# A graph layer with experts: first stage reordered, attention rows by transfer, pacing fills by window parity

**Trace summary.** The page is one execution under the profiler, slowest core; times in us unless marked ns, Lnnn a source line. Parts: engine busy times, 40 slices in busy tenths (PEclk is TensorE's granted clock), DMA queues, the critical chain, the costliest instruction groups (busy, mean ns, idle before and its releaser), DMA issues.

```text
span 2307.9 us, 28834 instructions
## 1 busy us (share of the span) xinstructions
PE 1412.2 (61%) x6897; PEld 1099.3 (48%) x6897; DVE 1283.7 (56%) x2572; ACT 790.2 (34%) x2841; POOL 1328.3 (58%) x1702
## 2 busy tenths in 40 slices
PE   5999600456553666656564656666565556665687
PEld 2444300345453555545453545555454445555575
DVE  5450125665455573657464756656565646665682
ACT  3544202332332242334333333333333333333351
POOL 0435686864656565666667565666656666666500
PEclk9999855687776788778677777777777777777788
DMA  5558583332222222222223222222223332222300
GB/s 131 165 163 210 172 244 83 96 83 54 71 69 77 71 76 68 74 76 78 76 73 92 69 77 70 75 74 73 73 69 83 80 81 75 74 76 73 70 4 4
DMA packets 86548, 202.09 MB, mean 88 GB/s; under 512 B 32445, under 2 KB 44663, under 8 KB 82341
## 3 DMA queue, kind: packets, MB, share of 16 engines
q0 software_dynamic: 57552, 147.97, 24.3%
q10 hardware_dynamic: 9596, 33.95, 4.9%
q1 hardware_dynamic: 19201, 18.44, 2.9%
HBM read 160.14 MB, written 40.07 MB: 87 GB/s over the span
## 4 chain that ended last, share of the span: by engine, by line
PE 22%; another core or an unknown queue 22%; DVE 16%; ACT 13%; issue 12%; DMA 1%; DVEq 1%; ACTq 0%; POOL 0%; POOLq 0%
PE y_ps L1500 12%; ACT rows L1389 9%; PE hid_ps L1486 8%; ACT hT L1379 4%; DVE fold_ps L1066 2%; DVE rows L1062 2%; DVE er_hot L1019 2%; DVE rden L1051 1%; DMA b1t<-in_L_ffn_b_dram 1%; DVE score L1021 1%; DVE xo L1223 1%; PE gate_ps L1463 1%; DVE ex L1053 0%; DVE xo L1215 0%
## 5 line engine op out<-in xcount | busy, mean ns | idle before, releaser
L899 POOL DMA_INDIRECT rows<-table,idx_st x982 | 940.3, 958 | 278.7 <-issue 261.4
L1500 PE MATMUL y_ps<-w,hT 128*128 128x256 f32 (+1 forms) x1920 | 598.0, 471 | 646.8 <-ACT hT L1379 563.5
L1500 PEld LDWEIGHTS y_ps<-w,hT 128*128 128x128 f32 (+1 forms) x1920 | 429.2, 233 | 774.8 <-ACT hT L1379 603.1
L1486 PE MATMUL hid_ps<-zT,w 128*128 128x128 f32 (+1 forms) x3840 | 511.2, 295 | 23.9 <-issue 23.4
L1486 PEld LDWEIGHTS hid_ps<-zT,w 128*128 128x128 f32 x3840 | 496.7, 210 | 44.8 <-issue 40.3
L1379 ACT ACTIVATE hT<-hid_ps,b1t 128x128 f32<-128x128 f32 (+1 forms) x960 | 270.0, 365 | 686.7 <-remote 507.5
L1389 ACT ACTIVATE rows<-rows,ex 128x65 f32<-128x65 f32 x1320 | 325.8, 345 | 266.0 <-DVE ex L1053 236.9
L1223 DVE SCALAR_TENSOR_TENSOR xo<-y_ps,cw,xo 128x256 f32<-128x256 f32 (+1 forms) x240 | 116.0, 483 | 406.7 <-PE y_ps L1500 235.7
L1066 DVE TENSOR_TENSOR fold_ps<-rows,fold_ps 128x780 f32<-128x780 f32 (+1 forms) x348 | 326.3, 938 | 28.4 <-issue 4.5
L907 POOL DMA_INDIRECT out_dram<-xo,oid x30 | 30.1, 1003 | 518.3 <-DVE oid L1229 518.3
L579 PE MATMUL feat_ps<-wc,xnT 128*125 128x512 f32 x480 | 220.2, 603 | 0.5 <-ACT xnT L517 0.5
(11 more groups left out here) (197 smaller groups left out, 1013.5 us busy)
## 6 DMA issues: line engine op xcount, KB each, us to landing
table<-stage ACTq DMA_DIRECT2D x30, 924.0 KB
rows<-table,idx_st POOLq DMA_INDIRECT x982
w<-in_L_ffn_W_dram SPq DMA_DIRECT2D x16, 512.0 KB
node_row<-ranked SPq DMA_DIRECT2D x30, 132.0 KB
table<-stage ACTq DMA_DIRECT2D x30, 107.2 KB
x_all<-in_x_dram SPq DMA_DIRECT2D x2, 1120.0 KB
wc<-_L_gnn_conv_weights_dram ACTq DMA_DIRECT2D x2, 1024.0 KB, 9.3
x_all<-in_x_dram SPq DMA_DIRECT2D x2, 560.0 KB
```

Source lines behind the costliest of these rows:

```text
L899: q.indirect_dma_start(buf[:, k, :], None, table, bass.IndirectOffsetOnAxis(idx[:, col + k:col + k + 1], 0)).then_inc(landed, 16)
L1486: last = t.matmul(hid_ps[e % 2][:, m * P:m * P + n], w1[:, e, k, m * P:(m + 1) * P], zT[:, k, 0:n], start=(k == 0), stop=(k == KD - 1))
L1500: last = t.matmul(y_ps[p % 2][0:n, (e % 2) * D:(e % 2 + 1) * D], hT[e % 2][:, k, 0:n], w2[:, e, k, :], start=(k == 0), stop=(k == KH - 1))
```

**Old kernel.**

| what | value |
|---|---|
| median of 3 runs | 2303.42 us (2295.31 to 2304.75) |
| the profiled execution, its own time | 2309.62 us |
| its span | 2307.9 us |
| its mean granted TensorE clock | 0.779 |
| busy: TensorE, VectorE, ScalarE, GpSimd | 1412.2, 1283.7, 790.2, 1328.3 us |
| of the chain that ended last: TensorE, VectorE, ScalarE, issue | 22%, 16%, 13%, 12% |
| GpSimd's row gathers (L899), 982 of them | 940.3 us busy, 958 ns each |
| GpSimd's fills in the second stage (L926), 485 of them | 218.6 us busy, 451 ns each |

**Reference program.**

```python
def reference(x, src, dst, edge_type, ...):      # x 3750x256, 123750 edges sorted by dst
    xn = layernorm(x)
    feat = einsum('ni,rhid->rnhd', xn, conv_weights)   # 8 relations, 4 heads of 64
    e = leaky_relu(sum(feat[type, src] * attn_l[type]) + sum(feat[type, dst] * attn_r[type]), 0.2)
    alpha = segment_softmax(e, dst)
    x = x + segment_sum(alpha * feat[type, src], dst) + h_bias
    z = layernorm(x)
    cw = top-2 of softmax(z @ gate_w + gate_b)         # 8 experts, hidden 512
    return x + sum_e cw[:, e] * (gelu(z @ W1[e] + b1[e]) @ W2[e] + b2[e])
```

**Patch.** In the first stage the attention rows come into all partitions by two transfers instead of sixteen matmuls and copies; the first group of x has 3 tiles instead of 5, is loaded ahead of everything else, and its norms come first on VectorE; the copy of the first edges goes through two other PSUM banks; VectorE searches 18 node columns and ScalarE 13 (before 16 and 15); the chunk gathers start in two parts (columns 0 to 17, then the rest) and are awaited in six; the second half of the attention products comes after the first chunk request; the node scores of the first three tiles are taken together after the third. TensorE's small steps for the ranks are put after tiles 12, 23 and 24 instead of 13, 25 and 27. In the second stage the fills write a ring of 8 buffers and two edge buffers that alternate with the window's parity, and the waits on earlier fills come at other places. `hn` is written into `z`.

```diff
-    GROUPS = ((0, 5), (5, 10), (10, 20), (20, 30))
+    GROUPS = ((0, 3), (3, 10), (10, 20), (20, 30))
+    LANDED = (10, 18, 23, 27, 30, 31)
-    LAG = 2
+    TOGETHER = 3
-    AT_OFFS, AT_DEG, AT_NB = 13, 25, 27
+    AT_OFFS, AT_DEG, AT_NB = 12, 23, 24
-    JD0, JD = 6, 16
+    JD0, JD = 6, 18
...
+        def scores_behind(i):
+            return range(TOGETHER) if i == TOGETHER - 1 else range(i, i + 1) if i >= TOGETHER else range(0)
...
+            load_x(0)
             for a, b in parts:
                 sp.dma_start(dst_sb[a:b, :], dst_v[a:b, :]).then_inc(dst_in, 16)
-            for i, a in enumerate((attn_l, attn_r)):
-                sp.dma_start(attn_row[0:1, i * FEAT:(i + 1) * FEAT], a.rearrange("r h d -> (r h d)").unsqueeze(0)
-                             ).then_inc(attn_in, 16)
-            load_x(0)
+            sp.dma_start(attnb[:, 0, :], attn_l.rearrange("r h d -> (r h d)").partition_broadcast(P)).then_inc(attn_in[0], 16)
             load_x(1)
+            sp.dma_start(attnb[:, 1, :], attn_r.rearrange("r h d -> (r h d)").partition_broadcast(P)).then_inc(attn_in[1], 16)
...
-            pool.wait_ge(chunk_ok, 1)
             for j in range(J1):
+                if j in (0, JD):
+                    pool.wait_ge(chunk_ok, 1 if j == 0 else 2)
                 g.indirect_dma_start(dchunk[:, j, :], None, dst.rearrange("(c e) -> c e", e=SEARCH),
...
+            norms(0)
+            dve.wait_ge(dst_in, NP)
+            go(v.tensor_copy(firsts[:], dst_sb[:].rearrange("p (c e) -> p c e", e=SEARCH)[:, :, 0]))
...
             dve.wait_ge(first_ok, 2)
             seeks(0, JD0)
-            norms(0)
-
-            dve.wait_ge(bcast_free, 2 * FB)
+            norms(1)
             dve.wait_ge(conv_in, 16 * KD)
-            for lr in range(2):
...
+            attention(0)
             dve.sem_inc(wa_ok, 1)
-            norms(1)
-
             seeks(JD0, JD)
-            dve.wait_ge(sought, J1 - JD)
-            go(v.tensor_scalar(cnt[:, JD:J1], signs[:], 0.5, NF / 2, ALU.mult, ALU.add))
-            go(v.tensor_scalar(cnt[:], cnt[:], -1.0, 0.0, ALU.add, ALU.max))
-            v.tensor_copy(chunk_u[:], cnt[:]).then_inc(chunk_ok, 1)
+            go(v.tensor_scalar(cnt[:, 0:JD], cnt[:, 0:JD], -1.0, 0.0, ALU.add, ALU.max))
+            v.tensor_copy(chunk_u[:, 0:JD], cnt[:, 0:JD]).then_inc(chunk_ok, 1)
...
+            attention(1)
             norms(2)
+            dve.wait_ge(sought, J1 - JD)
...
+            v.tensor_copy(chunk_u[:, JD:J1], cnt[:, JD:J1]).then_inc(chunk_ok, 1)
...
-            seeks(JD, JD + 5)
             normalize(0)
             normalize(1)
             transposed(0)
-            for i in range(T + LAG):
-                if i < T:
-                    features(i)
-                if i >= LAG:
-                    scores(i - LAG)
-                seeks(JD + 5 + 2 * i, JD + 7 + 2 * i)
+            act.wait_ge(bcast_ok, 2)
+            a.copy(first_b[:, 0:BANK], off_ps[0:TN, :]).then_inc(first_ok, 1)
+            a.copy(first_b[:, BANK:NF], score_ps[0:TN, 0:NF - BANK]).then_inc(first_ok, 1)
+            act.wait_ge(node_ok, 1)
+            act.wait_ge(first_ok, 2)
+            for i in range(T):
+                features(i)
+                for k in scores_behind(i):
+                    scores(k)
+                seeks(JD + 2 * i, JD + 2 + 2 * i)
...
-            for i in range(2 * FB):
-                if i >= FB:
-                    pe.wait_ge(bcast_free, i - FB + 1)
-                m.matmul(feat_ps[i % FB][:], ones[0:1, 0:P], attn_row[0:1, i * BANK:(i + 1) * BANK], start=True,
-                         stop=True).then_inc(bcast_ok, 1)
...
-    spacer = sb("spacer", [P, SURE // 2, PAUSE], U8)
-    space_end = sb("space_end", [P, 1], U8)
+    EDGE, RING = 2, 8
+    space_edge = [sb(f"space_edge{i}", [P, EDGE, PAUSE], U8) for i in range(2)]
+    space_ring = sb("space_ring", [P, RING, PAUSE], U8)
+    space_end = [sb(f"space_end{i}", [P, 1], U8) for i in range(2)]
...
+            def spacing(n):
+
+                if n < EDGE or n >= EDGE + 2 * RING:
+                    return space_edge[par][:, n % EDGE, :]
+                return space_ring[:, (n - EDGE) % RING, :]
...
-            after(pool, spaced, w * 3)
+            if not isinstance(w, int) or w >= 2:
+                fills((w - 1) * 3)
             for k in range(SURE):
+                if k == 2 * EDGE and (not isinstance(w, int) or w >= 1):
+                    fills(w * 3)
...
-                        if k % (SURE // 2) == 0:
-                            pool.wait_ge(spaced, w * 3 + k // (SURE // 2) - 1)
-                            alone(pool, pool_passed)
+                        if k in (SURE, SURE + SURE // 2 - 2 * EDGE):
+                            fills(w * 3 + (1 if k == SURE else 2))
                         spaced_gather(k)
                         more(k + 1)
```

More of the change, by code:

```diff
@@ L210, in phase1 @@
         dchunk = t("dchunk", [TN, J1, SEARCH], I32)
-        attn_row = dchunk[0:1].rearrange("p j e -> p (j e)")[:, 0:2 * FEAT].bitcast(F32)
         spacer = dchunk[:].rearrange("p j e -> p (j e)")[:, 0:W * 70].bitcast(U8).rearrange("p (w e) -> p w e", w=W)
@@ L245, in phase1 @@
         x_in = [sem(f"x_in{g}") for g in range(len(GROUPS))]
-        dst_in, et_in, conv_in, attn_in, hb_in = (sem(n) for n in ("dst_in", "et_in", "conv_in", "attn_in", "hb_in"))
+        dst_in, et_in, conv_in = (sem(n) for n in ("dst_in", "et_in", "conv_in"))
+        attn_in = [sem(f"attn_in{i}") for i in range(2)]
         ident0, ident_ok, pool_const, pool_mask = (sem(n) for n in ("ident0", "ident_ok", "pool_const", "pool_mask"))
         ones_ok, cols_ok = sem("ones_ok"), sem("cols_ok")
-        bcast_ok, bcast_free = sem("bcast_ok"), sem("bcast_free")
+        bcast_ok = sem("bcast_ok")
         first_x_ok, first_ok = sem("first_x_ok"), sem("first_ok")
@@ L253, in phase1 @@
         wa_ok = sem("wa_ok")
-        chunk_ok, chunk_in = sem("chunk_ok"), [sem(f"chunk_in{g}") for g in range(3)]
+        chunk_ok, chunk_in = sem("chunk_ok"), [sem(f"chunk_in{g}") for g in range(len(LANDED))]
         bins_ok, offs_ok, rank_ok = sem("bins_ok"), sem("offs_ok"), sem("rank_ok")
@@ L272, in phase1, with landing_of @@
         NP = 16 * len(parts)
+        def landing_of(j):
+            return next(g for g, hi in enumerate(LANDED) if j < hi)
+        def scores_behind(i):
+            return range(TOGETHER) if i == TOGETHER - 1 else range(i, i + 1) if i >= TOGETHER else range(0)
         starts_at = {lo: i for i, (lo, hi) in enumerate(RANKED)}
@@ L333, in _ @@
                     g.memset(stage[i][:, :, h * HC + HD:h * HC + HD + 1], 1.0).then_inc(cols_ok, 1)
-            pool.wait_ge(chunk_ok, 1)
             for j in range(J1):
+                if j in (0, JD):
+                    pool.wait_ge(chunk_ok, 1 if j == 0 else 2)
                 g.indirect_dma_start(dchunk[:, j, :], None, dst.rearrange("(c e) -> c e", e=SEARCH),
                                      bass.IndirectOffsetOnAxis(chunk_u[:, j:j + 1], 0)
-                                     ).then_inc(chunk_in[min(j // 10, 2)], 16)
+                                     ).then_inc(chunk_in[landing_of(j)], 16)
             pool.wait_ge(rank_ok, 1)
@@ L371, in _ @@
             v.tensor_scalar(node_h[:], node_f[:], -0.5, None, ALU.add).then_inc(node_ok, 1)
[L372 to L376, removed]
             def norms(g):
@@ L397, in seeks, with attention @@
                                        accum_out=cnt[:, j:j + 1]))
-            dve.wait_ge(first_ok, 2)
-            seeks(0, JD0)
-            norms(0)
-            dve.wait_ge(bcast_free, 2 * FB)
-            dve.wait_ge(conv_in, 16 * KD)
-            for lr in range(2):
+            def attention(lr):
+                dve.wait_ge(attn_in[lr], 16)
                 for k in range(KD):
@@ L409, in _ @@
                                        scratch[:].rearrange("p (a d) -> p a d", d=HD), AX_X, ALU.add))
+            norms(0)
+            dve.wait_ge(dst_in, NP)
+            go(v.tensor_copy(firsts[:], dst_sb[:].rearrange("p (c e) -> p c e", e=SEARCH)[:, :, 0]))
+            dve.wait_ge(ident_ok, 1)
+            v.tensor_tensor(first_x[:], bc(firsts[:], 1, TN), bc(ident[0:TN, 0:TN], 2, CF), ALU.mult
+                            ).then_inc(first_x_ok, 1)
+            dve.wait_ge(first_ok, 2)
+            seeks(0, JD0)
+            norms(1)
+            dve.wait_ge(conv_in, 16 * KD)
+            attention(0)
             dve.sem_inc(wa_ok, 1)
-            norms(1)
             seeks(JD0, JD)
-            dve.wait_ge(sought, J1 - JD)
-            go(v.tensor_scalar(cnt[:, JD:J1], signs[:], 0.5, NF / 2, ALU.mult, ALU.add))
-            go(v.tensor_scalar(cnt[:], cnt[:], -1.0, 0.0, ALU.add, ALU.max))
-            v.tensor_copy(chunk_u[:], cnt[:]).then_inc(chunk_ok, 1)
+            go(v.tensor_scalar(cnt[:, 0:JD], cnt[:, 0:JD], -1.0, 0.0, ALU.add, ALU.max))
+            v.tensor_copy(chunk_u[:, 0:JD], cnt[:, 0:JD]).then_inc(chunk_ok, 1)
```

(52 more changed lines are left out.)

**Estimate beforehand.** In the first stage, TensorE's and GpSimd's paths run side by side to one barrier, so only shortening both counts. 2303.4 - 20 (first stage) - 2 (first windows) = about 2281 us, between 2264 and 2299.

**Effect.** New time over old: 1.0149, so slower.

The changed kernel takes 2335.49 us (median of 10 runs, 2314.77 to 2359.81), the kernel before 2295.74 us beside it (10 runs, 2292.88 to 2304.75): ratio 1.0149, 95% interval [1.0114, 1.0184]. One run of the changed kernel, 2359.81 us, fell in a slower state of the chip, and the ratio and its interval leave it out. The kernel is slower by 1.5%, where 1% faster was forecast.

What follows compares the result with a forecast made beforehand.

Steps and rivals of the forecast that it cites:

- The head of the first stage: TensorE's path: sixteen broadcast matmuls (13.99 us) and six searches (5.4 us) leave; products start at 22 us, stage ends near 264.
- GpSimd's path in the first stage: First 18 chunks' gathers start near 55 us instead of 85.00; path ends some 30 us earlier, no longer setting the barrier.
- the first half of the rival: First stage: the queues' extra load from broadcast transfers delays x, and TensorE halts for late ranks.
- The 20 us counted for the stage: First stage's gain on TensorE's path: its end moves from 284 to 264 us.
- the fourth: Second stage's fills: saved GpSimd waits return as waits for output rows; nothing counted beyond a microsecond or two in first windows.
- The rival: Late x halts TensorE; second stage loses about 1% through engine phase or clock; about 2316 us; slower given chance 0.07.

**Why the prediction was wrong.**

**The main cause.** The change took away a gap of about 0.9 us between two gathers at a window's start (the first gather waited 0.90 us for the last fill before; after, only 0.16 to 0.19 us lie there in most windows), and with it some 54 us. With that one wait put back and all else as changed, the kernel took 2282.61 us, against 2336.83 us for the change and 2310.35 us for the kernel before on the same chip. This was measured on that chip; on a slower one, where the kernel before takes 2406.74 us and the change was not run, the change with the wait put back took 2414.52 us, no faster than before.

**The head of the first stage was right.** It was said that products would start near 22 us instead of 41.3, with the sixteen broadcast matmuls and six searches out of their way, and that the stage would end near 264 us instead of 284. They started at 18.21 us and the second stage at 256.99 us, 27.1 us earlier; from the first product to the last it took 232.4 us, before 227.8. Alone this first stage ran at 0.984 of before on one chip and 0.992 on another.

**GpSimd's path in the first stage was right.** Its chunk gathers were to start near 55 us instead of 85.00 and its path to end some 30 us earlier and no longer set the barrier. They started at 51.88 us, the path ended at 244.4 instead of 272.8 us, and the last products ran until 250.6 us. TensorE was not halted for late ranks, the first half of the rival. The 20 us counted for the stage were too few: the last products ended 18.5 us earlier (269.1 us before), the barrier 27.1 us, about as much as GpSimd's path (28.4 us), which before had ended last.

**The step that failed is the fourth: the fills were counted as nothing.** It was argued that what GpSimd saves at the gap it waits later for the output rows, since it waited 14.5 us a window there. GpSimd did wait longer there (262.6 instead of 232.6 us in 16 windows), so its slack was read rightly. Wrong was the step from "GpSimd has slack" to "its gap is worth nothing": the gap was worth something to TensorE and ScalarE. Without it the gelu of expert 3, which waits for TensorE's hidden product, starts 43.1 us into a window instead of 39.9 us, and the rest of the window is as long as before (21.6 and 21.9 us). Those are means of 13 windows. Windows in which GpSimd pauses at that place for another reason hardly lose (gelu at 37.4 to 40.4 us, with the gap 36.1 to 40.6), the others do (45.5 to 49.8 us, with the gap 41.3 to 45.6); from the first window to the last it makes 64.2 us a window without the gap against 62.3 with it.

**The rival was right in side, by luck, and short in size (2316 us).** It had the second stage lose 1% through the phase of its engines or the clock; the stage lost 2.5% (51.6 of 2023.8 us) to the missing gap. The mean granted clock was 0.777 against 0.779 before. With the gap put back it was 0.784, without it 0.773, but what follows the gelu of expert 3, where TensorE has most to do, took no longer without the gap, so the clock did not make the windows longer. Neither does the earlier start or the new length of the first stage: with the old second stage behind the new first one they keep their pace (62.4 against 62.2 us). Nor is it `hn` in `z`: with a buffer of its own the kernel took 2340.90 us, as slow as the change.

**What stays open.** That the missing wait is the cause is shown on one chip; that any pause at that place serves as well is suggested by the windows that have one. What holds TensorE's signal back while the gathers follow each other closely is not shown: by the records the product was done 28 us before ScalarE could use it, and with the gap put back still 21 us. The Trainium skill ("Perfetto Trace Analysis", section "Tensor Engine Instruction") says that the end of a matmul in a profile is estimated, and that its semaphore is pushed only after PSUM, the memory of TensorE's results, has acknowledged every byte. The trace agrees as far as it goes: record end at 2149.48 us, gelu at 2177.87 us. In this window the signal was late rather than the matmul: the signal of the next eight matmuls, which stand behind it in TensorE's program and take 3.77 us by their records there and at least 1.89 us in other windows of this trace, is recorded at 2177.93 us, 0.09 us behind its own. Unless TensorE took them out of order, the hidden product had been done before them. How long before, and what held the signal, is not told. Nor was the gap's place settled: the kernel with it after the fourth gather ran only on the slower chip. Why the short gap did not help there, with expert 3's signal at 50.3 to 54.8 us in the windows that had it, is open too.

**What to carry to other kernels.**

An engine's idle time can be of use to another engine: before a wait is removed because its engine has slack, look at what the others do in and right behind that wait, in several windows, and not only at their mean: here some windows lost 7 us and others almost nothing. Where a stream of gathers is paced on purpose, count its gaps as part of the design, and after a change compare not only the engine that was sped up but the time from a window's start to each step of the engines beside it. When a change has two halves, time each alone: here one gained 0.8 to 1.6% and the other lost 1.75%.

**What the runs showed of the hardware that was not expected.**

- On one chip a gap of 0.9 us in a stream of gathers, one every 1.4 us, brought 54 us in 30 windows. Without it TensorE's finished signal reached ScalarE about 3 us later in the mean, and window by window by where GpSimd paused: with a pause of 0.59 us or more at that place the gelu of expert 3 came at 37.4 to 40.4 us, with 0.16 to 0.19 us at 45.5 to 49.8 us. On another chip a gap of 1.02 us did not help (50.3 to 54.8 us); pauses of 4.55 us or more went with 39.3 to 43.5 us.
- A signal of TensorE can come far behind its matmul's record. In the window shown, by the recorded semaphore updates it is 28.4 us without the gap and 21.0 us with it for expert 3, whose product falls among the gathers, and 0.01 to 0.02 us for experts 5 to 7 of the same windows, after the gathers. Without the gap two groups of matmuls that lie one behind the other signalled 0.09 us apart there, though the second takes 3.77 us by its records.
- The transfers of instructions don't tell the two apart. In the window shown four of the six start 21.9 to 33.1 us after its start without the gap, and 22.9 to 33.2 us with it, while the gelu starts at 49.8 and 41.9 us.
- One chip ran the same kernel before at 2406.74 us where two others took 2306 and 2310 us. Ratios of different chips should not be set side by side for an effect of this size.
